# Cross attention: batch steps written out instead of looped, and GpSimd's key split ahead of its second mask conversion

### Which function is being tuned?

```python
x = x + _L0_xattn_ref(_layernorm(x), ctx_1024, ctx_1024, ctx_1024, ...)   # no mask
...
x = x + _L3_xattn_ref(_layernorm(x), ctx_1024, ctx_1024, mask_Bx1xSxS2_ik1, ...)

# both, per batch element:
q, k, v = split_heads(query @ Wq.T + bq), split_heads(key @ Wk.T + bk), split_heads(value @ Wv.T + bv)
attn = jnp.einsum('bhqd,bhkd->bhqk', q, k) * hd ** (-0.5)
attn = jnp.where(mask == 0, jnp.float32(-1000000000.0), attn)             # layer 3 only
p = jax.nn.softmax(attn, axis=-1)
out = jnp.einsum('bhqk,bhkd->bhqd', p, v)
return out.transpose(0, 2, 1, 3).reshape(B, S, D) @ Wo.T + bo
```

### Which lines change?

All 19 steps are emitted one by one for every engine, with constants in the waits and without the increments behind them. On GpSimd the key split of a step with "prep" now stands between the `MT` and the `MB` conversions, and no longer waits for `MB`.

```diff
--- before.py
+++ after.py
@@ -427,9 +427,7 @@
 
     def previous(self):
 
-        if self.i.r is None and self.i.c - 1 in FLAGS:
-            return Step(self.i - 1, 1 - self.u, **FLAGS[self.i.c - 1])
-        return Step(self.i - 1, 1 - self.u)
+        return Step(self.i - 1, 1 - self.u, **FLAGS.get(self.i.c - 1, {}))
 
     def before(self, at):
 
@@ -450,14 +448,8 @@
     def at(i):
         return Count(None, 0, i)
 
-    for i in (-2, -1, 0):
-        emit(Step(at(i), i % 2, **FLAGS[i]))
-    with engine.Fori(0, 6) as r:
-        for v in range(2):
-            emit(Step(Count(r, 2, 1 + v), (1 + v) % 2))
-    emit(Step(at(13), 1))
-    for i in (14, 15, 16):
-        emit(Step(at(i), i % 2, **FLAGS[i]))
+    for i in range(FIRST, B + 1):
+        emit(Step(at(i), i % 2, **FLAGS.get(i, {})))
 
 
 
@@ -648,6 +640,17 @@
                                 pool.dma_start(MTS[1 - s.u][64 - 64 * g:128 - 64 * g, 6 * n:6 * n + 6, :],
                                                MT[1 - s.u][64 * g:64 * g + 64, 6 * n:6 * n + 6, :])\
                                     .then_inc(mts_loaded, 16)
+                if s.prep:
+                    b = s.i + 2
+                    own_wait(pool, done["k"], count("k", 3, b), passed)
+                    own_wait(pool, ks_stored, b * (16 * NTERM), passed)
+                    nc.gpsimd.tensor_copy(kpart[0][:, :], k32[:, :]).then_inc(split, 1)
+                    own_wait(pool, split, b * 4 + 1, passed)
+                    nc.gpsimd.tensor_tensor(k32[:, :], k32[:, :], kpart[0][:, :], ALU.subtract).then_inc(split, 1)
+                    own_wait(pool, split, b * 4 + 2, passed)
+                    nc.gpsimd.tensor_copy(kpart[1][:, :], k32[:, :]).then_inc(split, 1)
+                    own_wait(pool, split, b * 4 + 3, passed)
+                    nc.gpsimd.tensor_tensor(kpart[2][:, :], k32[:, :], kpart[1][:, :], ALU.subtract).then_inc(split, 1)
                 if masked and s.prep:
                     b = s.i + 2
                     own_wait(pool, top_done, (s.i + 1) * (NUNIT * TOPS), passed)
@@ -659,19 +662,6 @@
                         pool.dma_start(mask_in[:, :], A["mask"][b.v, n * P:(n + 1) * P, :]).then_inc(mb_loaded, 16)
                         own_wait(pool, mb_loaded, b * 32 + 16 * (n + 1), passed)
                         convert(MB[s.u][:, n, :], mask_in, P, mb_done)
-                if s.prep:
-                    b = s.i + 2
-                    if masked:
-                        own_wait(pool, mb_done, b * 2 + 2, passed)
-                    own_wait(pool, done["k"], count("k", 3, b), passed)
-                    own_wait(pool, ks_stored, b * (16 * NTERM), passed)
-                    nc.gpsimd.tensor_copy(kpart[0][:, :], k32[:, :]).then_inc(split, 1)
-                    own_wait(pool, split, b * 4 + 1, passed)
-                    nc.gpsimd.tensor_tensor(k32[:, :], k32[:, :], kpart[0][:, :], ALU.subtract).then_inc(split, 1)
-                    own_wait(pool, split, b * 4 + 2, passed)
-                    nc.gpsimd.tensor_copy(kpart[1][:, :], k32[:, :]).then_inc(split, 1)
-                    own_wait(pool, split, b * 4 + 3, passed)
-                    nc.gpsimd.tensor_tensor(kpart[2][:, :], k32[:, :], kpart[1][:, :], ALU.subtract).then_inc(split, 1)
 
             run_steps(pool, emit)
```

### What did one profiled run look like?

How to read it: one execution, slowest core, us unless ns; L and a number is a source line. 1 busy time by engine, 2 the same in 40 slices (tenths; PEclk the granted TensorE clock), 3 DMA queues, 4 the chain that set the end, 5 groups by cost and what they waited for, 6 DMA issues and landing times. The chain is left out here.

```text
span 6408.7 us, 132065 instructions
## 1 busy us (share of the span) xinstructions
PE 4963.8 (77%) x43784; PEld 2704.8 (42%) x43784; DVE 3694.8 (58%) x10243; ACT 3045.3 (48%) x5808; POOL 1352.5 (21%) x912
## 2 busy tenths in 40 slices
PE   3898999965777569999976497343898889889956
PEld 1333333323444259989875365231232323333324
DVE  5887888847566434444441233125676667667638
ACT  1777777872333223333332244111465556566654
POOL 1111111102333110000006200333343424343202
PEclk7999999987677679999987798675899889999976
DMA  3433334401000142222214221224434443444200
GB/s 104 97 84 79 79 79 83 79 2 36 16 20 15 26 112 67 66 67 64 69 44 129 63 72 46 71 61 121 108 102 102 103 92 87 109 103 100 56 4 13
DMA packets 350472, 453.77 MB, mean 71 GB/s; under 512 B 31112, under 2 KB 269872, under 8 KB 349824
## 3 DMA queue, kind: packets, MB, share of 16 engines
q1 hardware_dynamic: 323984, 355.24, 23.6%
q0 software_dynamic: 25856, 90.29, 5.0%
HBM read 308.79 MB, written 124.05 MB: 68 GB/s over the span
## 5 line engine op out<-in xcount | busy, mean ns | idle before, releaser
L688 ACT ACTIVATE L_at_E<-L_at_ring 128x512 f32<-128x512 f32 (+1 forms) x3328 | 1805.0, 594 | 895.3 <-PE L_at_ring L842 845.9
L753 DVE CUSTOM_DVE_ANT_0 L_at_junk<-L_at_mx,L_at_MB 128x401 bf16<-128x401 f32 x2048 | 1064.4, 573 | 522.1 <-PE L_at_mx L891 508.9
L758 DVE TENSOR_REDUCE L_at_mpart<-L_at_mx 128x2 f32<-128x802 f32 x1024 | 967.9, 989 | 212.1 <-PE L_at_mx L891 203.2
L875 PE MATMUL L_at_o<-L_at_E,L_at_V 128*9 128x256 f32 x13312 | 1058.8, 391 | 12.4 <-issue 5.1
L891 PE MATMUL L_at_mx<-L_at_K,L_at_QE 48*128 48x401 bf16 x4096 | 753.3, 351 | 161.8 <-DMA L_at_QE<-L_qs 81.4
L2875 PE MATMUL L_at_c_ps<-L_at_band,L_at_A 128*128 128x129 f32 x6144 | 741.5, 277 | 16.7 <-issue 15.3
L842 PE MATMUL L_at_ring<-L_at_QE,L_at_K 50*128 50x256 bf16 (+1 forms) x6656 | 670.1, 280 | 84.7 <-issue 37.4
L2875 PEld LDWEIGHTS L_at_c_ps<-L_at_band,L_at_A 128*128 128x128 f32 x6144 | 713.9, 193 | 39.8 <-issue 19.3
L3028 DVE CUSTOM_DVE_ANT_0 L_at_E<-L_at_c_ps,L_at_neg 128x256 f32<-128x256 f32 x512 | 197.4, 422 | 482.1 <-PE L_at_c_ps L2875 482.1
L842 PEld LDWEIGHTS L_at_ring<-L_at_QE,L_at_K 50*128 50x128 bf16 (+1 forms) x6656 | 212.4, 96 | 612.2 <-ACT L_at_E L688 314.5
L862 PE MATMUL L_at_ring<-L_at_MT,identb 64*64 64x512 bf16 x1536 | 320.9, 406 | 146.6 <-ACT L_at_E L688 46.6
(11 more groups left out here) (442 smaller groups left out, 6793.6 us busy)
## 6 DMA issues: line engine op xcount, KB each, us to landing
L_ks<-L_at_kpart SPq DMA_DIRECT2D x192, 400.2 KB, 4.3
L_at_K<-L_ks SPq DMA_DIRECT2D x128, 600.4 KB, 9.6
L_at_band<-L_taps SPq DMA_DIRECT2D x128, 390.0 KB, 3.5
L_at_ctx<-in_ctxT_dram SPq DMA_DIRECT2D x32, 800.5 KB, 4.5
L_at_mask_in<-in_mask_dram POOLq DMA_DIRECT2D x32, 800.5 KB, 4.7
L_at_mask_in<-in_maskT_dram POOLq DMA_DIRECT2D x32, 768.0 KB, 9.3
L_hk_ctxT<-in_ctxT_dram SPq DMA_DIRECT2D x16, 800.5 KB, 4.4
L2a_at_ctxT<-in_ctxT_dram SPq DMA_DIRECT2D x16, 800.5 KB, 6.2
```

The costliest lines, as they stand in the source:

```text
L688: nc.scalar.activation(E[slot % NE_BUF][0:rows, g, :, :], bank(slot, "s", g)[0:rows, :].rearrange("p (e q) -> p e q", e=2), ACT.Exp, scale ...
L753: nc.vector.tensor_tensor_reduce(out=junk[:, 2 * (k % 2) + g, :], in0=mx_ps[k % 2][:, g, 0:CH], in1=MB[1 - s.u][:, qt, at:at + CH], scale= ...
L758: nc.vector.tensor_reduce(mpart[:, p // HALF, :, col, j], mx_ps[k % 2][:, :, 0:CH], axis=AX.X, op=ALU.max).then_inc(top_done, 1)
L875: last = nc.tensor.matmul(o_ps[32 * k:32 * k + HD + 1, 0:S], V[u][0:rows, t, 4 * quad + k, :], E[slot % NE_BUF][0:rows, k % 2, k // 2, :], ...
```

### How long did it take before?

| | |
|---|---|
| measured time, median of 3 (lowest, highest) | 6397.09 us (6389.32, 6403.9) |
| the profiled execution's own time | 6410.33 us |
| its span; mean granted TensorE clock | 6408.7 us; 0.857 of full |
| PE busy, PEld busy | 4963.8 us (77%), 2704.8 us (42%) |
| DVE, ACT, POOL busy | 3694.8 us (58%), 3045.3 us (48%), 1352.5 us (21%) |
| instructions | 132065 |

### What happened to the run time?

New time over old: 0.9742, so faster.

The kernel after the change takes 6234.72 us (median of 4 runs, 6220.87 to 6253.78) against 6400.49 us before; the ratio is 0.9742, with a 95% interval of 0.9706 to 0.9779. Two executions of one kernel differ by up to 39 us here (6221.1 and 6259.8 us), so single profiles are read by stage.

A forecast was written before the change was run, and what follows sets the result against it. TensorE was taken to set the pace in both cross attentions. 6397 - 43 (layer 0) - 48 (layer 3) - 12 (GpSimd order) = 6294 us, stated as 6291 us because lower-clock steps may become rarer; range 6262 to 6314.

The forecast's parts named there:

- the loop's jumps back: Both cross attentions: TensorE stands still 3.5 then 7.9 us where the loop goes back, then runs slower; straight code removes this.
- Layer 0: Layer 0's cross attention: five jumps back at 82.0 - 73.5 us each, 43 us saved by writing the steps out.
- Layer 3: Layer 3's cross attention: five jumps back at 108.2 - 98.6 us each, 48 us saved by writing the steps out.
- an undisturbed step: Layer 3's loop: the step without a jump, 98.6 us with TensorE busy 90.1 us, taken as the reference.
- the loop's body runs two long steps without a stop: Inside the loop's body: no such stop, so straight code of any length is expected to be fetched in time.
- Increments and register compares are hidden: Inside each step: removing the increments and register compares gives nothing.
- The new GpSimd order: Start of layer 3's attention: the split begins about 15 us sooner, counted once as 12 us saved.
- the order does nothing in the steady state: Steady steps: split and mask conversions, 38.4 us busy per step, leave GpSimd idle before the next step; no gain.
- The rival: Straight code fetched late, some 11 us at each of 24 steps, giving about 6558 us; chance of slower 0.03.

### Why the prediction had the right direction and too little of it

**The main cause is the loop's jumps back, and it was named.** In the kernel before, TensorE stood still for its own instructions 80 us in the twelve looped steps of masked layer 3 and 38 us in those of layer 0, and ran at the lower of its two clock levels (0.54 us instead of 0.34 us for the same matmul) for some 3 to 8 us behind each stop. With all steps written out these stops are 1 us and 5 us. What TensorE stood still for is the loading of its instructions: in each of the 18 stops of over 2 us in layer 3's looped steps, a 16 KB packet of the instruction queue q8 ended 1.4 to 2.5 us before the matmuls went on, and the six rounds loaded 118 such packets, 20 for each round. The straight steps load 97, and there TensorE waits for them 0.9 us in all. A loop of three rounds of four steps, with everything inside a step unchanged, was 31 to 64 us faster than the loop of six rounds of two, for six jumps fewer. The Trainium skill, "Advanced Engine Details and Errata", section ISA Cache, gives TensorE 128 KB of instruction memory in lines of 256 instructions to 16 KB; an estimate from it and from the trace's counts is that a round of layer 3 (some 4,010 matmuls and weight loads) needs about 250 KB, so the loop's first instructions are gone when it jumps back. The trace agrees: 20 packets of 16 KB per round are over 300 KB, TensorE's waits, increments and register additions included. Section Control Flow Timing of the same page puts a taken branch at about 51 ns and a compare-and-branch at 108 ns; the 3.5 and 7.9 us that the trace shows at one jump are therefore, by it, not the branch itself, and the trace has an instruction load in each of the two stops. Why a load comes late once more some 110 us behind the jump stays open.

**Layer 0: right.** The forecast was 43 us, five jumps at the difference of a step with a jump and one without (82.0 and 73.5 us); the stage lost 44.5 us.

**Layer 3: the step that failed.** The prediction took 98.6 us for an undisturbed step, because the neighbour with the jump took 108.2 us, and said that the loop's body runs two long steps without a stop. Neither holds. Behind each jump in layer 3 comes a third stop, of 2.8 to 3.6 us and some 110 us later, with low clock after it, in the very step taken as the reference. The list of waits before said so: 12 stops of up to 3.9 us ahead of the mask matmuls, where the jumps explain five. A looped step without any stop takes 94.1 us (seen with four steps per round), a straight one 92.7 us. So 48 us was counted where the twelve steps lost 124.5 us, and 101 us with GpSimd's old order kept (1159.4 us). The kernel before also had a straight full step in it, step 13: 91.0 us, with 982 weight loads in its window where others have 1002. An estimate from this is 91.0 x 1002 / 982 = 92.9 us for a whole step; twelve such steps would be 1260.6 - 12 x 92.9 = 146 us shorter, which shows 48 us to be far too little.

**Increments and register compares are hidden: wrong for layer 3, right for layer 0.** In layer 3 the matmul that adds the mask follows the start of the products with V after 0.75 us in the loop and 0.67 us in straight code, by the median of the slots, of which a step has 52; the bound from this is 52 x 0.08 = 4 us per step, and the full-clock steps show 94.1 - 92.7 = 1.4 us, so 17 to 50 us in twelve. With three separate increments per slot on TensorE the kernel took 6345.1 us, and 6232.3 us with one. How much of the loop's excess comes from its increments and how much from its register arithmetic is not shown. In layer 0 a looped step of 73.5 us became 73.4 us. That one increment, which the compiler merged with the waits, cost nothing (6234.7 us without it), nor did VectorE's 128 per step by an amount that the runs resolve (6246.5 us).

**The new GpSimd order: right in kind, too small.** The forecast was 12 us, all of it at the start of layer 3, because the first row-maximum matmul would come that much sooner. The start did become 12.6 us shorter, but the size was partly luck: counted from the first context load, that matmul came 7 us sooner (54.4 us against 61.8 us), and the rest was won by the end of step 0. With the old order in straight code the kernel took 6269.0 us, 34 us more, and with the new order alone in the loop it took 20 us less than the kernel before (9 to 30). That the order does nothing in the steady state is therefore doubtful in straight code, where steps 1 to 12 took 1159.4 us with the old order and 1136.1 us with the new one. It is not shown either: that is one trace each, and three traces with the new order spread from 1136.1 to 1148.1 us.

**The sum.** Writing the steps out alone, with the old order, gave a ratio of 0.9783, which is 139 us, where 91 us was counted; the order gave the rest, 27 us. The rival, that straight code is fetched late in every step, did not happen: in the twelve straight steps of layer 3 one stop of 0.9 us is left. It happens now and then: other straight kernels have two to seven such stops there, of up to 3.9 us, and in each of those over 1 us a packet of instructions ended.

### What carries over to other kernels?

Price a loop's overhead from a step that the kernel runs outside the loop, if it has one, and not from its quieter neighbour in the same round: part of what the jump costs came 110 us later here. Count the stops in the list of waits and compare with the number of rounds; a surplus wants a cause before the sum is made. Where the engine stood still for nothing but its own instructions, look whether a packet of the instruction queue lies in the stop. Where TensorE sets the pace in short groups of matmuls, separate increments between them are paid, as here; one that rides on another instruction was free.

### What did the runs show of the hardware?

TensorE's instructions are loaded in packets of 16 KB while it runs, one for some 250 matmuls and weight loads. In the 18 stops for them in layer 3's loop TensorE went on 1.4 to 2.5 us after a packet had ended.

Two more sequencer instructions of TensorE between two groups of matmuls lengthened the gap by 0.31 us (0.94 against 0.63 us) and the kernel by 0.18 us per slot, while two waits and an increment in one instruction cost no more than one wait.

An add on VectorE with two inputs in SBUF was held up by GpSimd. Timelines of both engines in the kernel after:

```profile
5162.30 5.38 POOL L612 TENSOR_SCALAR L_at_MT<-L_at_mask_in 128x1536 bf16<-128x1536 int32 x1 [13.26 <-DMA L_at_mask_in<-in_maskT_dram]
```

```profile
5162.55 4.10 DVE L777 TENSOR_TENSOR x<-L_at_xo,L_at_bo 128x256 f32<-128x256 f32 x1
```

```profile
5167.20 1.01 PE L881 MATMUL L_at_mx<-L_at_K,L_at_QE 48*128 48x401 bf16 x2 [2.63 <-DVE L_at_mpart L743]
```

Alone the add takes 0.42 us. Here it took 4.10 us, TensorE waited 2.63 us for the row maxima behind it and then ran at the lower clock for some 6 us; this step took 96.6 us instead of 92.7 us. It happened in 5 of 12 steps after the change and in 8 of 12 with the old order; but it was 8 of 12 with VectorE's increments put back and 4 of 12 with TensorE's, both with the new order, so the number is not shown to hang on the order. The Trainium skill, "SBUF — State Buffer", section SBUF: two separate sides, says that VectorE and GpSimd share one pair of ports, held for a whole instruction, and that the loser is blocked. The traces agree in kind: in those after the change and with the old order every one of the 13 long adds began inside a conversion, and every add begun outside one took 0.42 or 0.43 us. A long add ended 1.0 us before the conversion's recorded end each time.

The lower clock came behind stops and not with a slower pace: with three increments per slot and 103 us per step, the granted clock read 1.00 in ten of the twelve steps, and the two others (0.98 and 0.97) held a stop of 1.5 and one of 2.3 us.
